# Rotary halves swapped by a VectorE shuffle instead of by transfers

## What was changed

The features of a head are put in another order on the host (16 even, 16 odd, 16 even, 16 odd), so that the two partners of a rotation lie 16 rows apart in a block of 32. VectorE then makes `swp` with its shuffle, reading two bf16 as one 4-byte word. The transfers are gone from Pool's list, the sine and cosine tables are laid out to match (4 copies instead of 8, an `angles` input of 128 rows instead of 96), and the entries of VectorE's list move to 2 steps behind a unit.

```diff
+SWAP = [i ^ 16 for i in range(32)]
...
-                        self.due[s + 3].append(("rope7", tg, 0))
+                        self.due[s + 2].append(("rope7", tg, 0))
                 elif tg == 3:
-                    sin = s + (4 if m == 5 else 5)
+                    sin = s + 2
                     add = max(sin + 2, 20 * (m - 1))
...
-            def exchange(j, lo, hi, done):
-                for a, b in ((0, 32), (32, 0), (64, 96), (96, 64)):
-                    e.dma_start(out=swp[j][a:a + 32, lo:hi], in_=raw[j][b:b + 32, lo:hi]).then_inc(done, 16)
...
-                    if m == NP - 1:
-                        w.wait_ge(s_evac, use("q", m, j, tg))
-                        w.wait_ge(s_rope, 2 * (NP - 3) + j + 1)
-                        exchange(j, 512 * tg, 512 * (tg + 1), d_swp7[tg])
-                    elif tg == 3:
-                        w.wait_ge(s_evac, use("q", m, j, 3))
...
-                        exchange(j, 0, S, d_swp[j])
...
-            def products(lo, hi, target, s_prod, n, s_sum):
+            def products(lo, hi, target, s_turn, s_prod, n, s_sum):
 
                 for j in range(2):
-                    e.tensor_mul(swp[j][:, lo:hi], swp[j][:, lo:hi], sin_t[:, lo:hi])
+                    e.stream_shuffle(swp[j][:, lo:hi].bitcast(F32), raw[j][:, lo:hi].bitcast(F32), SWAP).then_inc(s_turn, 1)
+                for j in range(2):
+                    w.at(e.tensor_mul(swp[j][:, lo:hi], swp[j][:, lo:hi], sin_t[:, lo:hi]), s_turn, 2 * n + j + 1)
...
             def rope0(tg):
-                w.wait_ge(d_swp0[tg], 128)
-                w.wait_ge(d_wave, 128)
+                w.wait_ge(s_raw0, 2 * tg + 2)
+                w.wait_ge(d_wave, 64)
...
             def rope_sin(m, j):
-                w.wait_ge(d_wave, 128)
-                w.at(e.tensor_mul(swp[j][:], swp[j][:], sin_t[:]), d_swp[j], 64 * m)
+                w.wait_ge(d_wave, 64)
+                if m > 1:
+                    w.wait_ge(s_rope, 2 * (m - 2) + j + 1)
+                else:
+                    w.wait_ge(s_rope0, 4)
+                w.at(e.stream_shuffle(swp[j][:].bitcast(F32), raw[j][:].bitcast(F32), SWAP), s_evac, use("q", m, j, 3)).then_inc(s_swp, 1)
+                w.at(e.tensor_mul(swp[j][:], swp[j][:], sin_t[:]), s_swp, 2 * (m - 1) + j + 1)
...
             def rope7(tg):
-                w.wait_ge(d_swp7[tg], 128)
+                w.wait_ge(s_evac, use("q", NP - 1, 1, tg))
+                w.wait_ge(s_rope, 2 * (NP - 2))
```

More of the change, by code:

```diff
@@ L238, in build_nc @@
     b2_d = nc.dram_tensor("fc2_bias", [D], F32, kind="ExternalInput")
-    ang_d = nc.dram_tensor("angles", [96, S], F32, kind="ExternalInput")
+    ang_d = nc.dram_tensor("angles", [128, S], F32, kind="ExternalInput")
     idn_d = nc.dram_tensor("ident", [128, 128], F32, kind="ExternalInput")
@@ L374, in build_nc @@
         d_x, d_idn, d_msk, d_const, d_ang, d_wave = sems("d_x", 8), sem("d_idn"), sem("d_msk"), sem("d_const"), sem("d_ang"), sem("d_wave")
-        d_wqk, d_wv, d_swp, d_swp0, d_swp7 = sems("d_wqk", 2), sems("d_wv", 4), sems("d_swp", 2), sems("d_swp0", 4), sems("d_swp7", 4)
+        d_wqk, d_wv = sems("d_wqk", 2), sems("d_wv", 4)
         d_dqin, d_dqout, d_g2row, d_g2rep = sems("d_dqin", 3), sems("d_dqout", 3), sem("d_g2row"), sem("d_g2rep")
@@ L380, in build_nc @@
         s_bn, s_ag, s_lnv, s_r1, s_nb, s_xnb, s_T, s_xn = (sem(n) for n in ("s_bn", "s_ag", "s_lnv", "s_r1", "s_nb", "s_xnb", "s_T", "s_xn"))
-        s_sin, s_qk0, s_raw0, s_v0, s_v0out, s_sq0, s_cos0, s_rope0 = (sem(n) for n in ("s_sin", "s_qk0", "s_raw0", "s_v0", "s_v0out", "s_sq0", "s_cos0", "s_rope0"))
+        s_sin, s_swp0, s_swp, s_swp7, s_qk0, s_raw0, s_v0, s_v0out, s_sq0, s_cos0, s_rope0 = (sem(n) for n in ("s_sin", "s_swp0", "s_swp", "s_swp7", "s_qk0", "s_raw0", "s_v0", "s_v0out", "s_sq0", "s_cos0", "s_rope0"))
         s_use, s_evac, s_sq, s_cos, s_rope, s_sq7, s_cos7, s_rope7 = (sem(n) for n in ("s_use", "s_evac", "s_sq", "s_cos", "s_rope", "s_sq7", "s_cos7", "s_rope7"))
@@ L446, in sync_prog @@
                 load_x(t)
-            e.dma_start(out=ang[0:96, :], in_=ang_d[:]).then_inc(d_ang, 16)
+            e.dma_start(out=ang[:], in_=ang_d[:]).then_inc(d_ang, 16)
             for t in range(1, NT):
@@ L525, in load_wv @@
                             in_=bass.AP(wv_d, 256 * p, [[D, 128], [128 * D, NCH], [1, 256]])).then_inc(d_wv[p], 16)
-            def exchange(j, lo, hi, done):
-                for a, b in ((0, 32), (32, 0), (64, 96), (96, 64)):
-                    e.dma_start(out=swp[j][a:a + 32, lo:hi], in_=raw[j][b:b + 32, lo:hi]).then_inc(done, 16)
-            def exchange0(j, tg):
-                w.wait_ge(s_raw0, 2 * tg + j + 1)
-                exchange(j, 512 * tg, 512 * (tg + 1), d_swp0[tg])
             load_wqk(0)
@@ L543, in gpsimd_prog @@
                     w.wait_ge(s_sin, 1)
[L544 to L552, removed]
+                    for r in (0, 64):
+                        e.dma_start(out=cos_t[r:r + 64, :], in_=wave[0:64, :]).then_inc(d_wave, 16)
+                        e.dma_start(out=sin_t[r:r + 64, :], in_=wave[64:128, :]).then_inc(d_wave, 16)
             for s in range(-1, ns):
@@ L565, in gpsimd_prog @@
                     _, m, j, tg, _ = piece
-                    if m == NP - 1:
-                        w.wait_ge(s_evac, use("q", m, j, tg))
-                        w.wait_ge(s_rope, 2 * (NP - 3) + j + 1)
-                        exchange(j, 512 * tg, 512 * (tg + 1), d_swp7[tg])
-                    elif tg == 3:
-                        w.wait_ge(s_evac, use("q", m, j, 3))
[L572 to L575, removed]
-                        exchange(j, 0, S, d_swp[j])
-                        if j == 1 and m + 2 < NP:
-                            w.wait_ge(s_use, use("q", m, 1, 3))
-                            load_wqk(m + 2)
+                    if tg == 3 and j == 1 and m + 2 < NP:
+                        w.wait_ge(s_use, use("q", m, 1, 3))
+                        load_wqk(m + 2)
                 if s == 100:
@@ L620, in scalar_prog @@
                     w.wait_ge(d_ang, 16)
-                    e.activation(wave[0:96, :], ang[0:96, :], AF.Sin).then_inc(s_sin, 1)
+                    e.activation(wave[:], ang[:], AF.Sin).then_inc(s_sin, 1)
             w.wait_ge(s_g2p, 2)
@@ L720, in rope0 @@
             def rope0(tg):
-                w.wait_ge(d_swp0[tg], 128)
-                w.wait_ge(d_wave, 128)
-                products(512 * tg, 512 * (tg + 1), qb[0], s_cos0, tg, s_rope0)
+                w.wait_ge(s_raw0, 2 * tg + 2)
+                w.wait_ge(d_wave, 64)
+                products(512 * tg, 512 * (tg + 1), qb[0], s_swp0, s_cos0, tg, s_rope0)
             for t in range(NT + 3):
@@ L863, in rope7 @@
             def rope7(tg):
-                w.wait_ge(d_swp7[tg], 128)
+                w.wait_ge(s_evac, use("q", NP - 1, 1, tg))
+                w.wait_ge(s_rope, 2 * (NP - 2))
                 w.wait_ge(s_sc, 40 * (NP - 2))
-                products(512 * tg, 512 * (tg + 1), qb[(NP - 1) % 2], s_cos7, tg, s_rope7)
+                products(512 * tg, 512 * (tg + 1), qb[(NP - 1) % 2], s_swp7, s_cos7, tg, s_rope7)
             def gain(fc):
@@ L1254, in _constants @@
     s = wrap(ang)
+    c = wrap(ang + np.pi / 2)
     _CONST_CACHE.update(
-        angles=np.concatenate([wrap(ang + np.pi / 2), -s, s], axis=0),
+        angles=np.concatenate([c[:16], c[:16], c[16:], c[16:], -s[:16], s[:16], -s[16:], s[16:]], axis=0),
         ident=np.eye(128, dtype=np.float32),
         cmask=(np.arange(128)[:, None] <= np.arange(128)[None, :]).astype(np.float32),
-        wperm=np.array([64 * h + 2 * k + par for h in range(H) for par in range(2) for k in range(32)]),
+        wperm=np.array([64 * h + 2 * k + par for h in range(H) for b in range(2) for par in range(2) for k in range(16 * b, 16 * b + 16)]),
     )
```

## What the kernel has to compute

```python
# per core: x is (2048, 1024); 16 heads of 64
xn = layernorm(x)
q, k, v = xn @ Wq, xn @ Wk, xn @ Wv
q, k = rope(q), rope(k)          # t * cos + t_rot * sin; t_rot[2i] = -t[2i+1], t_rot[2i+1] = t[2i]
s = (softmax(causal(q @ k.T / 8)) @ v) @ Wo
h = layernorm(xn) * gamma + beta
z = silu(h @ dequant(fc1_q, fc1_scales) + b1) @ dequant(fc2_q, fc2_scales) + b2
out = x + s * silu(xn + 0.5 * z)
```

## Baseline

| | |
|---|---|
| time, median of 3 runs | 1009.87 us (1009.5 to 1012.56) |
| profiled execution | span 1007.3 us on the slowest core (996.7 to 1007.3 over the cores) |
| TensorE busy | 930.5 us (92%) |
| ScalarE busy | 492.1 us (49%) |
| VectorE busy | 425.3 us (42%) |
| Pool busy | 78.4 us (8%) |
| chain that ended last | TensorE 75%, ScalarE 8%, VectorE 7%, DMA 6%, issue 3%, Pool 1%; `DMA swp<-raw` alone 4.5% |

### Profiler output for the unedited kernel

The page is one execution under the profiler, slowest core; times in us unless marked ns, Lnnn a source line. Parts: engine busy times, 40 slices in busy tenths (PEclk is TensorE's granted clock), DMA queues, the critical chain, the costliest instruction groups (busy, mean ns, idle before and its releaser), DMA issues.

```text
span 1007.3 us, 15460 instructions; the slowest of 8 cores (996.7 to 1007.3 us)
## 1 busy us (share of the span) xinstructions
PE 930.5 (92%) x6430; PEld 430.5 (43%) x6430; DVE 425.3 (42%) x709; ACT 492.1 (49%) x637; POOL 78.4 (8%) x162
## 2 busy tenths in 40 slices
PE   1688979999999999987799999999999999999997
PEld 1464334444544445332244444444444444444443
DVE  3675647575746676556511111000033333333433
ACT  4853768888888888867843433434300010000000
POOL 1431201010100110311000000000000000000000
PEclk9999999999999999998999999999999999999999
DMA  9853968657656858752089999763563414333210
GB/s 230 217 108 65 276 183 267 213 165 230 200 177 200 228 150 248 193 167 85 1 219 284 282 297 291 165 151 106 154 256 136 144 66 157 136 91 118 72 51 35
DMA packets 89622, 171.65 MB, mean 170 GB/s; under 512 B 8416, under 2 KB 45424, under 8 KB 88432
## 3 DMA queue, kind: packets, MB, share of 16 engines
q1 hardware_dynamic: 76768, 152.23, 49.2%
q0 software_dynamic: 12784, 18.43, 9.8%
HBM read 132.41 MB, written 37.76 MB: 169 GB/s over the span
## 4 chain that ended last, share of the span: by engine, by line
PE 75%; ACT 8%; DVE 7%; DMA 6%; issue 3%; POOL 1%; SPq 0%; DVEq 0%; POOLq 0%
PE ps L1182 22%; PE ps L1219 22%; PE ps L1151 9%; PE ps L1024 6%; PE ps L1198 6%; PE ps L1130 5%; PE ps L982 5%; DMA swp<-raw 5%; ACT pb L643 4%; DMA xbuf<-x 2%; DVE raw L769 1%; ACT linv L656 1%; ACT linv L655 1%; ACT xnb L604 1%; POOL swp L529 1%
## 5 line engine op out<-in xcount | busy, mean ns | idle before, releaser
L643 ACT ACTIVATE pb<-ps,negub 128x1024 bf16<-128x1024 f32 (+1 forms) x320 | 298.3, 982 | 76.9 <-PE ps L1130 74.7
L1182 PE MATMUL ps<-xn,w1t 128*128 128x512 bf16 x1024 | 221.2, 379 | 0.0
L677 ACT ACTIVATE yst<-ps,b 128x512 bf16<-128x512 f32 x128 | 88.0, 687 | 131.3 <-PE ps L1182 131.3
L1182 PEld LDWEIGHTS ps<-xn,w1t 128*128 128x128 bf16 x1024 | 100.2, 98 | 120.7
L683 ACT ACTIVATE tf<-tf 128x512 f32<-128x512 f32 x32 | 20.2, 630 | 257.8 <-DVE tf L951 257.8
L1024 PE MATMUL ps<-xn,wqk 128*64 128x512 bf16 x896 | 119.7, 385 | 1.2 <-DVE run L813 0.8
L1219 PE MATMUL ps<-w2a,ybuf 128*128 128x512 bf16 x512 | 115.7, 379 | 0.0
L1219 PE MATMUL ps<-w2b,ybuf 128*128 128x512 bf16 x500 | 113.1, 379 | 0.0
L1130 PE MATMUL ps<-qk,qk 64*128 64x512 bf16 (+3 forms) x640 | 98.7, 359 | 14.2 <-ACT pb L643 13.6
L1151 PE MATMUL ps<-pb,v_tm 128*64 128x512 bf16 (+3 forms) x640 | 91.4, 363 | 11.2 <-DVE o_fm L899 6.1
L1151 PE MATMUL ps<-pb,ones 128*64 128x512 bf16 (+3 forms) x640 | 89.0, 358 | 0.0
(11 more groups left out here) (99 smaller groups left out, 644.5 us busy)
## 6 DMA issues: line engine op xcount, KB each, us to landing
dqi<-fc_q SPq DMA_DIRECT2D x64, 512.0 KB, 6.5
dqs<-fc_scales SPq DMA_DIRECT2D x64, 512.0 KB, 8.2
y_spill<-yst SPq DMA_DIRECT2D x32, 512.0 KB, 6.7
ybuf<-y_spill SPq DMA_DIRECT2D x7, 2048.0 KB, 9.6
w_deq<-dqo SPq DMA_DIRECT2D x48, 256.0 KB, 4.0
xbuf<-x SPq DMA_DIRECT2D x16, 512.0 KB, 7.1
w1t<-w_deq SPq DMA_DIRECT2D x32, 256.0 KB, 7.0
xt<-x SPq DMA_DIRECT2D x16, 512.0 KB, 4.5
```

The source lines that it names most:

```text
L643: w.at(e.activation(fap(pbuf[n_done % 6], [[512, 2], [1, n]], offset=off), fap(ps[i], [[512, 2], [1, n]], offset=off), AF.Exp, bias=bias, ...
L677: w.at(e.activation(yst[f % 3][:, 512 * tg:512 * (tg + 1)], ring[n % 4], AF.Silu, bias=b1[:, f:f + 1]), s_fc1, n + 1).then_inc(s_silu, 1)
L1182: last = e.matmul(ring[n % 4], w1t[f % 4][:, 128 * fc:128 * (fc + 1)], xn[:, S * fc + 512 * tg:S * fc + 512 * (tg + 1)], start=(fc == 0), ...
```

## A guess before measuring

TensorE was taken to bound attention, fed while VectorE empties the two filler banks. About 9.5 us of stalls returned, less 1.5 us charged, gave net 8 us: likeliest 1001.8 us, 8 times in 10 between 996 and 1008 us.

## Measured

New time over old: 1.0063, so slower.

The kernel became slower: the ratio of its time to the time before is 1.0063 (95% interval 1.0039 to 1.0088), medians 1017.37 us against 1010.07 us. On 1010.07 us the ratio is 6.4 us. The medians are over all executions, and the ratio leaves out those few in which the cores of one die ran at a lowered granted clock.

What follows compares the result with a forecast made beforehand.

Steps and rivals of the forecast that it cites:

- the charge for VectorE's bursts: Attention: shuffle and sine product back to back hold an evacuation up, costing TensorE 1.5 us.
- has room: Steady part of attention: VectorE, busy 159.5 of 250 us, can take the added 11 to 20 us of shuffles.
- only helps: Attention: beginning the products earlier makes the sums ready earlier too, taken as pure help; no separate size given.
- the two banks of filler: Attention: TensorE stays fed as long as VectorE empties the two banks that filler products share; TensorE busy 240.5 of 250 us.
- The way to the other side: Long VectorE bursts cost TensorE about 1 us per rotation, nothing returns at 135 us: 1016 us; slower by over 0.3%: 0.07.
- the wait at 135 us: Attention: stall around 135 us should return 5.7 us plus about 1.5 us of clock; the rival has dequantization take it over.
- The gain: Attention: removing the transfer waits around 135 us and at 443 us returns together about 9.5 us.
- The price of a shuffle: VectorE: 0.7 to 1.2 us per long shuffle, a quarter for the 16 small ones, 11 to 20 us in all.

## Review

### Why the prediction was wrong

The prediction was 1001.8 us, faster, with a range of 996 to 1008 us; the kernel became 0.63% slower, at a median of 1017.37 us.

- **Main cause.** The 12 long shuffles, 1310 ns each, stand back to back with the sine product, 2.5 us without a break, two of attention's 160 steps behind a unit of q or k. Behind them in VectorE's list stand a step's masks (products on ScalarE's exponentials, without which TensorE can't make the values) or a norm maximum, and TensorE waits for these: at six places before step 120, the same on all eight cores, for 0.84 to 1.42 us each time, where the kernel before has no such wait over 0.25 us. With these shuffles alone left out and the places kept, the six waits are gone, the ratio to the kernel before was 1.0006 (0.9982 to 1.003) instead of 1.0063 (1.0039 to 1.0088), and the dense part began at 496.3 us instead of 503.2 us (494.6 us before).
- **The step that failed: the charge for VectorE's bursts.** The prediction charged TensorE 1.5 us for an evacuation held up, since VectorE was busy 159.5 of 250 us and "has room", and took the earlier places as something that "only helps". Six jumps of 1.1 to 1.7 us before step 120 came of it, 7.8 us in sum. A share of busy time says nothing of what stands next in an in-order list. What stood there was missed as well: the prediction had TensorE fed as long as VectorE empties the two banks of filler, but five of the six waits were for masks, and only one for such a bank. With the products put back to their old places and every shuffle kept, VectorE was busier still (169.3 us of 250 on one core, against 165.5 us) and TensorE was back at 239.7 us of 250 from 235.8 us; the dense part began at 499.3 us. It takes both, the shuffle's time and its place ahead of the masks.
- **The way to the other side came out by luck.** The prediction named it, VectorE's bursts costing about 1 us at each of 16 rotations, and put it at 1016 us. Bursts did cost about that much, six times in attention up to step 120. But 16 us would be about 1026 us, and its condition, that the wait at 135 us would stay, did not come: TensorE worked 5.0 us of 5 there.
- **The gain was read from one core of one execution.** The prediction added up about 9.5 us from the slowest core. That core had waited 18.7 us for the transfers; the median of the eight is 5.5 us, and the other seven cores had begun the dense part at 490.0 to 494.8 us, not at its 503.6 us. Those waits did go away as forecast. With all shuffles left out, the removed transfers and the earlier products together gained 4.7 us inside attention (3.9 us late at its start, 0.8 us early at its end).
- **The front was left out of the sum.** The prediction had no term for it, and attention began 4.3 us later. My first explanation, the short shuffles of the first pair, fell: without them it still began 3.5 us late. Two parts were shown. Pool, freed of the exchange, issued the next weights 5.4 us earlier by the medians (44.6 instead of 50.0 us), so that they shared the transfers' time with the last rows of x, which landed at 61.9 instead of 53.8 us; with the loads held these landed at 56.4 us, and attention began 1.4 us earlier. The longer angle table, 1 MB instead of 768 KB ahead of most of x, was 1.1 us (96 rows again: 89.5 us instead of 90.6 us). But three executions with the same front began attention at 92.0, 91.6 and 91.4 us, so both sizes are rough, and the share of the short shuffles is not resolved. With the loads held and the short table 1.8 us were left; what makes them is open.
- **The price of a shuffle** was put at 0.7 to 1.2 us from passes of the same width; it was 1.31 us. The difference is small beside the others. The Trainium skill (VectorE: DVE Perf Modes, the perf-mode tier table) says that the shuffle exists at single rate only, at about 2400 ns for 2,048 elements; halved, that is an estimate of 1.2 us, and the 1310 ns measured here agree within a tenth.
- **What stays open.** The medians of the start of the dense part moved by 8.65 us, the time by 6.4 us. The time is that of the slowest core, and the dense part has differences of its own between cores: in the profiled execution after, the two slowest cores took 235 us for the first dense product's loop (504.1 to 739.1 us on one), where the others took 221 to 224 us; before, it was 221 to 228 us. On the slowest one TensorE waited in it 9.3 us for ScalarE's results and 1.8 us for weights, and from 625 to 645 us it had a granted clock of 0.83. No run shows whether the change has a part in that. Nor do the times separate the smaller parts: with the old places the ratio was 1.0052 (1.0025 to 1.008), with the loads held 1.0076 (1.0047 to 1.0104); for these the traces alone speak.

### What to carry to other kernels

When work moves onto an engine that runs its list in order, don't price it by the engine's share of busy time: look up what stands behind the new entry in the list, and which of it the bound engine needs in that step; here 1.3 us made TensorE wait 0.84 to 1.42 us at six entries, and not at others. Read a stall on all cores before adding it up, since the slowest core of one execution can be the exception. And when a transfer goes away, see what it had been holding back on its queue: loads behind it start earlier and can land on something that is needed sooner.

### What the runs showed of the hardware

VectorE's shuffle took 1310 ns for 1,024 four-byte words a lane and 441 ns for 256, so the 768 words between cost 869 ns, 1.13 ns each; if that holds down to the first word, an estimate from these two sizes, about 150 ns are fixed; the load of its mask that comes with each took 13 to 14 ns. By comparison a scalar pass over 1,024 four-byte words took 684 ns in the kernel before, and a two-operand bf16 pass over the same 2,048 elements 1226 ns in the kernel after, so a shuffle is as dear as one more product.

The jumps are repeatable: the delay of a step against the same step before was constant to some hundredths of a us over tens of steps, and then rose by 1.1 us in one; at step 21 the rise was 1.12 to 1.14 us in the four runs that have it. Medians over eight cores at single steps inside attention so showed parts of 0.7 us that no ratio of times did. The start of attention is not as sharp: it differed by 0.7 us between executions with the same front.
